# Routed expert products from split float32r weights, and two accumulating transfers in flight

### What is the reference?

```python
scores = softmax(xf @ gate_w.T)                   # 8 experts
weights, idx = top_k(scores, 2)
h = einsum('td,eid->eti', xf, w1)                 # gate product, 256 features
g = silu(h) * einsum('td,eid->eti', xf, w3)       # up product
eo = einsum('eti,edi->etd', g, w2)                # down product
y = sum of eo of the two picks, times their weights
z = silu(xf @ ws1.T) * (xf @ ws3.T) @ ws2.T       # shared expert
x = x + y + z
```

### What does the change do?

The up and gate product of a routed tile becomes three float32r products for each of its four blocks, so 12 matmuls of 512 columns in place of 4 in float32. For that ScalarE copies the tile's expert's up and gate weights, in two halves of 1,024 columns, as float32r hi, and the vector engine subtracts them from the raw weights for the lo; the two buffers are used in turn, one of them the shared expert's slot. They are made again for each tile, whether its expert is new or not. The transposed tile is split likewise. The down product stays as it was. The adding transfers count on two semaphores in turn; one waits for the one before it only where the tile before is of another expert or the tile is padding, which GpSimd reads from a table, and else only for the one before that.

```diff
@@ -260,6 +260,8 @@
...
+        other_of = at("other_of", [P, COLS], I32)
+        past = at("past", [P, COLS], F32)
@@ -280,7 +282,11 @@
...
         in_tile = at("in_tile", [P, TOP * TILES, 3, COLS], F32R, off=split_at + 8 * SLOT + 2 * 4096)
-        hT_x = at("hT_x", [P, 2, KB, P], F32, off=split_at + 8 * SLOT)
+        hT_x = at("hT_x", [P, 2, 2, KB, P], F32R, off=split_at + 8 * SLOT)
+        up_even = at("up_even", [P, 2, UPN], F32R, off=split_at + 8 * SLOT + 2 * 4096)
+        up_odd = wsplit[:, 0, :, 0:UPN]
@@ -697,11 +704,19 @@
             def add_rows(g):
                 s = g - TILES
                 pool.wait_ge(d["y"], s + 1)
-                after(pool, d["added"], 16 * s)
+                after(pool, added[s % 2], 16 * (s // 2))
+                before_ = (s + 1) // 2
+                if 0 < s < 3:
+                    pool.wait_ge(added[(s + 1) % 2], 16 * before_)
+                elif s >= 3:
+                    other = pool.value_load(other_of[0:1, s:s + 1], min_val=0, max_val=16)
+                    hold(pool, added[(s + 1) % 2], other + 16 * (before_ - 1), pool_held)
                 pool.indirect_dma_start(out=out[:, :], out_offset=bass.IndirectOffsetOnAxis(ap=ids[:, s:s + 1], axis=0), in_=yx[:, g % 3, :],
-                                        in_offset=None, bounds_check=ROWS - 1, oob_is_err=True, compute_op=ALU.add).then_inc(d["added"], 16)
+                                        in_offset=None, bounds_check=ROWS - 1, oob_is_err=True, compute_op=ALU.add).then_inc(added[s % 2], 16)
             pool.wait_ge(d["ids"], 1)
+            pool.wait_ge(d["others"], 1)
             pool.wait_ge(d["zero"], 32)
             for k in range(2):
                 pool.wait_ge(h_stored[k], 16 * (TILES // 2))
@@ -716,7 +731,8 @@
                         pool.wait_ge(x_stored[q], 16)
                 if i > TILES:
                     add_rows(i - 1)
-            pool.wait_ge(d["added"], 16 * ROUTED)
+            for k in range(2):
+                pool.wait_ge(added[k], 16 * ((ROUTED + 1 - k) // 2))
         def three(pe, out_, w_hi, w_lo, m_hi, m_lo, first, last):
@@ -1102,11 +1118,19 @@
                                slot_block(0, 1, k * 512, 512), k == 0, k == KB - 1)
                 mm.then_inc(d["up"], 1)
-            def up_x(g, raw):
-                pe.wait_ge(d["hT_x"], g - TILES + 1)
+            def up_of(s):
+                return up_odd if s % 2 else up_even
+            def up_x(g):
+                s = g - TILES
+                pe.wait_ge(d["hT_x"], s + 1)
                 pe.wait_ge(d["m"], g - 1)
+                w = up_of(s)
                 for k in range(KB):
-                    mm = nc.tensor.matmul(ps[:, g % 2, :], hT_x[:, g % 2, k, :], raw[:, k * 512:(k + 1) * 512], start=(k == 0), stop=(k == KB - 1))
+                    if k % 2 == 0:
+                        pe.wait_ge(d["ux"], 2 * s + k // 2 + 1)
+                    o = slice(k * 512, (k + 1) * 512)
+                    mm = three(pe, ps[:, g % 2, :], hT_x[:, g % 2, 0, k, :], hT_x[:, g % 2, 1, k, :], w[:, 0, o], w[:, 1, o], k == 0, k == KB - 1)
                 mm.then_inc(d["up"], 1)
             def m_t(g):
@@ -1206,7 +1230,7 @@
                     up_d(i + 1)
                 elif i + 1 < ALL:
                     raw[i + 1] = raw_of(i + 1)
-                    up_x(i + 1, raw[i + 1])
+                    up_x(i + 1)
                 for t in LOGITS.get(i, (i + AHEAD,) if i + AHEAD < TILES else ()):
                     logits(t)
                 if i == 10:
@@ -1378,7 +1402,7 @@
                 if g >= TILES:
                     act.wait_ge(d["up"], g - 1)
                 if g >= TILES:
-                    nc.scalar.copy(hT_x[:, g % 2, :, :], ps[:, 2 + g % 2, :].rearrange("p (k n) -> p k n", k=KB)).then_inc(d["hT_x"], 1)
+                    nc.scalar.copy(hT_x[:, g % 2, 0, :, :], ps[:, 2 + g % 2, :].rearrange("p (k n) -> p k n", k=KB)).then_inc(d["hx_hi"], 1)
                     return
                 nc.scalar.copy(hT_of(g)[:, 0, :, :], ps[:, 2 + g % 2, :].rearrange("p (k n) -> p k n", k=KB)).then_inc(d["hT_hi"], 1)
@@ -1426,10 +1450,26 @@
                         act.wait_ge(x_stored[0], 16)
                     nc.scalar.copy(mT_x[:, g % 2, :, :], m_in).then_inc(d["mT_x"], 1)
+            raw = {}
+            def ux_hi(g, half):
+                s = g - TILES
+                if half == 0:
+                    if s == 0:
+                        act.wait_ge(d["experts"], 1)
+                        for e in range(EXPERTS):
+                            act.wait_ge(raw_expert[e], 16)
+                    act.wait_ge(d["up"], max(g - 1, TILES))
+                    raw[g] = act.value_load(expert_of[0:1, s:s + 1], min_val=0, max_val=EXPERTS - 1)
+                o = slice(half * UPN // 2, (half + 1) * UPN // 2)
+                w = up_odd if s % 2 else up_even
+                nc.scalar.copy(w[:, 0, o], rawx[:, bass.ds(raw[g], 1), o].rearrange("p o n -> p (o n)")).then_inc(d["ux_hi"], 1)
             def scale_rows(g):
                 s = g - TILES
                 act.wait_ge(d["down"], g + 1)
-                after(act, d["added"], 16 * (s - 2))
+                if s >= 3:
+                    act.wait_ge(added[(s + 1) % 2], 16 * ((s - 1) // 2))
                 nc.scalar.activation(yx[:, g % 3, :], ps[:, 4 + g % 2, :], ACT.Copy, scale=gates[:, s:s + 1]).then_inc(d["y"], 1)
             exps(BATCH - 1, UNITS - 2)
@@ -1458,6 +1498,7 @@
                     hT_hi_d(i + AHEAD)
                 if i > TILES - 2 and i + 2 < ALL:
                     hT_hi_d(i + 2)
+                    ux_hi(i + 2, 0)
                 if i > TILES:
                     scale_rows(i - 1)
                 if i + 2 == TILES:
@@ -1469,7 +1510,11 @@
                 if i == 9:
                     exps_d(1)
                 if i == TILES - 2:
+                    ux_hi(i + 2, 0)
+                    ux_hi(i + 2, 1)
                     hT_hi_d(i + 2)
+                if i > TILES - 2 and i + 2 < ALL:
+                    ux_hi(i + 2, 1)
             scale_rows(ALL - 1)
@@ -1875,6 +1920,12 @@
                 chd.link(nc.vector.tensor_tensor(ends[:, :, 0:n], here, end, ALU.is_ge))
                 chd.link(nc.vector.tensor_reduce(ids_f[:, 0, :], ends[:, :, 0:n], AX.X, ALU.add))
                 nc.vector.tensor_copy(expert_of[:, :], ids_f[:, 0, :]).then_inc(d["experts"], 1)
+                last = tiles_of[:, 1, n:n + 1].broadcast_to([P, COLS])
+                chd.mark(nc.vector.tensor_tensor(past[:, :], iota_f[:, 0:COLS], last, ALU.is_ge))
+                chd.link(nc.vector.tensor_tensor(ids_f[:, 1, 1:COLS], ids_f[:, 0, 1:COLS], ids_f[:, 0, 0:COLS - 1], ALU.is_gt))
+                chd.link(nc.vector.tensor_tensor(ids_f[:, 1, 1:COLS], ids_f[:, 1, 1:COLS], past[:, 1:COLS], ALU.max))
+                nc.vector.tensor_scalar(other_of[:, 1:COLS], ids_f[:, 1, 1:COLS], 16.0, 0.0, ALU.mult, ALU.add).then_inc(d["others"], 1)
                 chd.link(nc.vector.tensor_tensor(slot_at[:, :, :], ps[:, 7, 2 * P:3 * P].rearrange("p (t e) -> p t e", t=TILES), before[:, 0, H - 1:H - 1 + TILES, :], ALU.add))
                 base = tiles_of[:, 2, :].rearrange("p (o e) -> p o e", o=1).broadcast_to([P, TILES, EXPERTS])
                 chd.link(nc.vector.scalar_tensor_tensor(out=slot_at[:, :, :], in0=base, scalar=float(P), in1=slot_at[:, :, :], op0=ALU.mult, op1=ALU.add))
@@ -1921,6 +1972,22 @@
                 chd.mark(nc.vector.tensor_tensor(gates[:, :], ps[:, 7, 2 * COLS:3 * COLS], gates[:, :], ALU.add))
                 chd.wait(chd.n)
                 nc.vector.scalar_tensor_tensor(out=ids[:, :], in0=ids_f[:, 0, :], scalar=-1.0, in1=ids_f[:, 1, :], op0=ALU.add, op1=ALU.add).then_inc(d["ids"], 1)
+            raw = {}
+            def ux_lo(g, half):
+                s = g - TILES
+                dve.wait_ge(d["ux_hi"], 2 * s + half + 1)
+                if half == 0:
+                    raw[g] = dve.value_load(expert_of[0:1, s:s + 1], min_val=0, max_val=EXPERTS - 1)
+                o = slice(half * UPN // 2, (half + 1) * UPN // 2)
+                w = up_odd if s % 2 else up_even
+                nc.vector.tensor_tensor(w[:, 1, o], rawx[:, bass.ds(raw[g], 1), o].rearrange("p o n -> p (o n)"), w[:, 0, o], ALU.subtract).then_inc(d["ux"], 1)
+            def hx_lo(g):
+                dve.wait_ge(d["hx_hi"], g - TILES + 1)
+                nc.vector.tensor_tensor(hT_x[:, g % 2, 1, :, :], ps[:, 2 + g % 2, :].rearrange("p (k n) -> p k n", k=KB), hT_x[:, g % 2, 0, :, :],
+                                        ALU.subtract).then_inc(d["hT_x"], 1)
             def mult_d(g):
                 dve.wait_ge(d["silu"], g + 1)
@@ -1970,6 +2037,9 @@
                 if i == 13:
                     lanes_of_picks(3)
                     tokens_of_picks()
+                if i > TILES - 2 and i + 2 < ALL:
+                    hx_lo(i + 2)
+                    ux_lo(i + 2, 0)
                 if i + 1 < ALL:
                     mult_d(i + 1)
```

(9 more changed lines are left out.)

### Where does the old version spend its time?

One profiled execution on the slowest core, in us unless ns is written; L12 is line 12 of the kernel. 1 busy time (PEld: TensorE's weight loads), 2 busy tenths in 40 slices (PEclk: granted clock), 3 DMA queues, 4 the chain that ended last, 5 costly groups with the idle time before them and its releaser, 6 DMA issues.

```text
span 1477.2 us, 23218 instructions
## 1 busy us (share of the span) xinstructions
PE 1405.5 (95%) x8192; PEld 1070.3 (72%) x8192; DVE 666.5 (45%) x1916; ACT 552.4 (37%) x1102; POOL 500.3 (34%) x507
## 2 busy tenths in 40 slices
PE   5999979999999999999999999999979979999995
PEld 4888868888888888888877777778658855444442
DVE  4788754334333333334466666666665571000000
ACT  3454431111111111111167777777772212333331
POOL 3555531202020201203265444654351023444442
PEclk9999979999999999999999999999999989999998
DMA  6000021011010101011000000000107504444443
GB/s 242 1 0 0 0 86 43 1 43 43 1 43 1 43 0 43 3 40 32 19 23 20 20 20 6 16 20 5 45 20 290 204 29 106 87 86 86 89 90 43
DMA packets 20528, 73.38 MB, mean 50 GB/s; under 512 B 2320, under 2 KB 3344, under 8 KB 18000
## 3 DMA queue, kind: packets, MB, share of 16 engines
q0 software_dynamic: 10176, 25.17, 8.6%
q1 hardware_dynamic: 10256, 46.93, 8.6%
HBM read 52.95 MB, written 19.14 MB: 49 GB/s over the span
## 4 chain that ended last, share of the span: by engine, by line
PE 87%; DVE 4%; ACT 3%; issue 2%; POOL 2%; DMA 1%; POOLq 0%; DVEq 0%; ACTq 0%
PE ps L724 19%; PE ps L726 18%; PE ps L725 18%; PE ps L1109 9%; PE ps L961 5%; PE ps L1146 4%; PE ps L985 2%; PE ps L953 2%; PE ps L1070 2%; ACT cols L1366 1%; DMA out<-yx,ids 1%; PE ps L1090 1%; ACT cols L1354 1%; PE ps L979 1%; PE ps L999 1%
## 5 line engine op out<-in xcount | busy, mean ns | idle before, releaser
L724 PE MATMUL ps<-feat,wsplit 128*128 128x512 f32 (+1 forms) x672 | 248.8, 370 | 8.3 <-POOL wsplit L575 2.9
L726 PE MATMUL ps<-feat,wsplit 128*128 128x512 f32 (+1 forms) x672 | 246.1, 366 | 0.0
L725 PE MATMUL ps<-feat,wsplit 128*128 128x512 f32 (+1 forms) x672 | 246.1, 366 | 0.0
L1229 ACT ACTIVATE sg<-ps 128x512 f32<-128x512 f32 x64 | 38.3, 598 | 380.6 <-PE ps L726 380.6
L1743 DVE CUSTOM_DVE_ANT_0 cols<-ps,msk 128x256 f32<-128x256 f32 (+1 forms) x512 | 148.7, 353 | 53.2 <-PE ps L953 34.9
L498 POOL CAST wsplit<-wraw 128x3072 fp32r<-128x3072 f32 x9 | 24.8, 2752 | 413.6 <-PEq L912 396.3
L1479 DVE TENSOR_TENSOR m_f<-ps,sg 128x512 f32<-128x512 f32 x64 | 44.2, 691 | 251.8 <-ACT sg L1229 251.8
L724 PEld LDWEIGHTS ps<-feat,wsplit 128*128 128x128 f32 x672 | 127.7, 190 | 32.4 <-issue 12.3
L1109 PE MATMUL ps<-rawx,hT_x 128*128 x312 | 143.8, 604 | 0.9 <-issue 0.4
L726 PEld LDWEIGHTS ps<-feat,wsplit 128*128 128x128 f32 x672 | 127.6, 190 | 20.4
L725 PEld LDWEIGHTS ps<-feat,wsplit 128*128 128x128 f32 x672 | 127.7, 190 | 20.1
(11 more groups left out here) (257 smaller groups left out, 2684.7 us busy)
## 6 DMA issues: line engine op xcount, KB each, us to landing
wraw<-weights SPq DMA_DIRECT2D x11, 1536.0 KB, 6.6
rawx<-weights SPq DMA_DIRECT2D x8, 1536.0 KB, 14.2
ctx_raw<-ctx_t SPq DMA_DIRECT2D x8, 512.0 KB, 4.5
h_rows<-hd POOLq DMA_DIRECT2D x16, 256.0 KB, 2.5
out<-acc SPq DMA_DIRECT2D x4, 1024.0 KB, 4.3
qkv_raw<-weights SPq DMA_DIRECT2D x6, 512.0 KB, 7.4
acc<-x SPq DMA_DIRECT2D x1, 3072.0 KB, 17.7
acc<-x SPq DMA_DIRECT2D x2, 512.0 KB, 7.3
```

The lines of the kernel that those rows point to most:

```text
L724: nc.tensor.matmul(out_, w_hi, m_hi, start=first, stop=False)
L725: nc.tensor.matmul(out_, w_lo, m_hi, start=False, stop=False)
L726: return nc.tensor.matmul(out_, w_hi, m_lo, start=False, stop=last)
```

### How long did it take before?

| | before |
|---|---|
| median of 3 runs | 1479.34 us |
| the profiled execution, its own time | 1479.17 us |
| its span | 1477.2 us |
| mean granted TensorE clock | 0.981 |
| PE busy | 1405.5 us (95%) |
| DVE busy | 666.5 us (45%) |
| ACT busy | 552.4 us (37%) |
| POOL busy | 500.3 us (34%) |

### Did it help?

About level: a run takes 0.49% less time than it did.

The changed kernel takes 1471.02 us (median of 8 executions, 1469.89 to 1475.85), beside 1479.26 us for the kernel before: a ratio of 0.9951, interval 0.9938 to 0.9964. It is 8.2 us faster, where 27 us were forecast, and lies outside the range of 1446 to 1465 us. The profiled execution took 1471.16 us, with a span of 1469.4 us.

The account below looks back on a forecast made before the run. TensorE was taken to bound the routed part; 33 us saved, less 3 us at the first tile and 3 us at the end, gave 27 us off 1479.3 us, written as 1452.5 us, 8 times in 10 between 1446 and 1465 us.

Parts of the forecast that it names:

- 12 matmuls at 0.23 us, 2.76 us: Routed tile's up and gate product: 12 float32r matmuls of 512 columns at 0.23 us take 2.76 us, replacing 3.65 us.
- TensorE bounds, 33 us less over 39 tiles: Routed part: only TensorE stands in the tile's period, so 0.84 us less per tile saves 33 us over 39 tiles.
- In pairs the transfers are not slower than TensorE: Adding transfers, 5.6 us each, would one after another be slower than TensorE's 5.14 us per tile; in pairs not.
- The first tile waits some 3 us: First routed tile: up and gate product waits some 3 us more for copies, subtractions and split of h, nothing hiding them.
- The end gives back 3 us: End of routed part: adding transfers still slower than TensorE at expert changes and in padding, costing some 3 us.
- The way to the other side: Register loads and port contention stretch splitting engines' or GpSimd's round to 6.4 us per tile: about 1498 us; slower 0.04.

### Why was the prediction right in its direction and wrong in its size?

- **Main cause.** The split products made TensorE's work short enough for the transfers' round to set the pace. GpSimd issues the gather of a tile only behind an adding transfer; it lands about 4.2 us later, the transposes wait for it, and ScalarE copies that tile's weights before it scales the rows of a later add. That round takes 10.8 us for two tiles. With each gather issued one add earlier, and nothing else moved, the kernel took 1458.8 us instead of 1471.0 us, the step from add to add fell from 5.60 to 5.26 us, and TensorE waited for no gather from 1250 to 1440 us. This is 12.2 of the 18.5 us by which the forecast was missed. ScalarE's part in the round is read from the trace only: with the rows scaled ahead of that copy, which should have opened the round as well, the kernel took 1470.1 us. There the vector engine's product m came later and issues on GpSimd grew.
- **"12 matmuls at 0.23 us, 2.76 us": right, within 0.1 us.** The product takes 2.76 and 2.86 us at two neighbouring tiles of the kernel with the earlier gathers.
- **"TensorE bounds, 33 us less over 39 tiles": the step that failed.** The sum took TensorE's new piece against the old period, tested ScalarE and the vector engine only by their busy time, and put TensorE's wait for the gathered rows at nothing. It never asked where the gather stands in GpSimd's program. The engines' work did fit, with copies of 1.04 us and subtractions of 1.23 us. But what closes a round is order and latency, not work: from the first routed product to the last TensorE was only 14.1 us faster (233.6 and 219.4 us), and the steps between adds fell from 5.96 to 5.60 us instead of to 5.14 us. With the earlier gathers TensorE was 26.6 us faster. The 6.4 us still missing from the 33 us have no experiment. In them lie the first product at half clock (below), products somewhat above 2.76 us, and waits for the product m.
- **"In pairs the transfers are not slower than TensorE": half right.** That one after another they would be too slow is shown, and more than was said: with the adds in order again (and no register load for them) the changed kernel took 1491.7 us, 12 us slower than the kernel before, at steps of 6.10 us instead of the 5.6 us of the forecast. Letting them overlap is worth 20.7 us. That it frees TensorE wholly was wrong, since the gather still stands behind the add, and at each change of expert the add still waits.
- **"The first tile waits some 3 us": mis-sized by 1.4 us.** Its product began 4.4 us later (1228.91 instead of 1224.52 us), as the sum of the last shared tile and a register load of 0.9 us stood ahead of the subtractions on the vector engine. The product itself was slow as well. After 4.6 us without work TensorE's first matmul took 0.50 us and the next two 0.23 and 0.31 us; then, from 1229.95 to 1232.93 us, the granted clock was 0.50, the level of 1.2 GHz instead of 2.4 GHz, and seven of the first twelve matmuls took 0.43 us instead of 0.23 us. The first add was 6.0 us later than before: from the start of the first down product to its scaling it is now 4.5 us instead of 2.9 us, most of it because ScalarE copies half of a later tile's weights in between (1.05 us).
- **"The end gives back 3 us": mis-sized.** It meant that the adds, slower than TensorE at the end, lag behind it. From TensorE's last down product to the last add it is 8.8 us instead of 6.9 us, which gives back 1.9 us. From the last add to the end it is 12.3 us in both kernels.
- **The account.** The forecast was 33 - 3 - 3 = 27 us; the profiled executions give 14.1 - 4.4 - 1.9 = 7.8 us. (1479.3 - 27 is 1452.3, and not the 1452.5 us that was written.) So 18.9 of the 19.2 us between these two sums lie in the 33 us; the other two terms were off by 1.4 and 1.1 us against each other.
- **The way to the other side** named register loads and port contention that stretch GpSimd's round, to a time of 1498 us. Both are there, in small. The order of adds written as constants, without the register load, gave 1468.5 us, 2.6 us less; the longer issues of adds were not taken away by any experiment.

A contention that would lengthen such adds is described in the Trainium skill: in "SBUF — State Buffer", section "Who interferes with whom", a vector instruction with two SBUF inputs contends with a GpSimd instruction that reads SBUF. The traces agree with it: the subtraction has both inputs in SBUF, an add that starts within it takes up to 2.64 us to issue instead of 1.59 us, and a gather up to 2.09 us instead of 1.06 us. That the issue of such a transfer counts as a read of SBUF, for its row numbers, was not tested.

### What carries over to other kernels?

When the engine that bounds a loop is made faster, write down the round that the other engines' program orders close with the transfers' latencies, from one issue through landing and back to the next, and divide it by the tiles that it spans. Fitting busy times say nothing of it; here one more tile of lead for the gather was worth 12.2 us and cost no buffer. A lead helps only against latency: where a row of transfers in order is itself slower than the bounding engine, the same lead gave at most some 3 us of 1491.7 us.

The round found in one place of a trace says where to try, and not what a try will give. Scaling the rows earlier was forecast from it at 1460 us and took 1470.1 us; leaving out the register load was forecast at 1461 us and took 1468.5 us. Both moved transfers' issues and the vector engine's work against each other.

### What was not expected of the hardware?

- An adding transfer's issue on GpSimd takes 1.59 us, but if it starts within the vector engine's subtraction of 1,024 columns (both inputs in SBUF, 1.23 us), it ends 1.47 us after that one: 2.04 us with 0.57 us of it left, 2.60 us with 1.14 us left. A gather, 1.06 us alone, does likewise and ends 0.93 us after the subtraction: 1.87 us with 0.94 us left. An add that started before the subtraction kept its 1.59 us (1301.44 and 1301.83 us). The landing of an add moves with it: 6.0 us after the start in the second of these, where 4.8 us was the median in the kernel before. A step saved ahead of an add (the register load, 0.7 us) gave only 2.6 us over the kernel; in that kernel 27 of the 39 adds took more than 1.7 us to issue, beside 4, which fits, though its share was not measured apart.
- GpSimd's load of one register, its wait and its addition put 0.7 us between scaled rows and add: 1.55 us with it, 0.83 us without.
